# Two transformer layers on one core: chunks sorted for the experts in blocks of 3, 5, 4 and 4 instead of 4, 4, 4 and 4

## What was changed

The first block has three chunks and the second five. What follows from it, by the formulas of the constants:

| | before | after |
|---|---|---|
| pairs of expert tiles in each block (PAIRS) | 12, 12, 12, 12 | 10, 14, 12, 12 |
| first half of each block's experts (START) | 108, 172, 236, 300 | 92, 172, 236, 300 |
| halves they spread over | 64, 64, 64, 48 | 80, 64, 64, 48 |
| places in 16 halves | 12, 12, 12, 16 | 8, 14, 12, 16 |
| KMAX, the most tiles that one expert can have | 16 | 20 |

C0, the tick at which each chunk enters the cross stage, and TICKS are the same.

```diff
-BLOCKS = (4, 4, 4, 4)
+BLOCKS = (3, 5, 4, 4)
 NC = sum(BLOCKS)
```

## The computation

```python
x = x + tanh(g_xattn[0]) * L0_xattn(layernorm(x), ctx)      # attention between the 16 heads of one token
x = x + tanh(g_ffn[0]) * L0_ffn(layernorm(x))               # experts, below
x = x + tanh(g_xattn[1]) * L1_xattn(layernorm(x), ctx)      # attention within 64 tokens
x = x + tanh(g_ffn[1]) * L1_ffn(layernorm(x))               # 8 experts, top 2, and 2 shared

def L0_ffn(x_flat):                                          # W1 (8, 128, 512), W2 (8, 512, 128)
    h = mod(x_flat[:, :2].sum(axis=1).astype(int32), 8)
    sel = stack([h, mod(h + 1, 8)], axis=1)
    for e in range(8):
        w = any(sel == e, axis=1) / 2
        acc += w[:, None] * (maximum(x_flat @ W1[e] + b1[e], 0) @ W2[e] + b2[e])
```

## Baseline

| | before |
|---|---|
| median of the runs | 1273.81 us |
| profiled execution, its own time | 1265.46 us |
| its span | 1263.7 us |
| mean granted TensorE clock | 0.924 |

### One profiled run, no edit

One profiled execution on the slowest core, in us unless ns is written; L12 is line 12 of the kernel. 1 busy time (PEld: TensorE's weight loads), 2 busy tenths in 40 slices (PEclk: granted clock), 3 DMA queues, 4 the chain that ended last, 5 costly groups with the idle time before them and its releaser, 6 DMA issues.

```text
span 1263.7 us, 23900 instructions
## 1 busy us (share of the span) xinstructions
PE 1124.9 (89%) x7368; PEld 965.1 (76%) x7368; DVE 957.1 (76%) x2069; ACT 682.0 (54%) x1939; POOL 692.6 (55%) x424
## 2 busy tenths in 40 slices
PE   5579974799889998896999999999999999999998
PEld 2356552688779887785989999999788888888886
DVE  4999999899999999988546444445867777777765
ACT  4434442466566765553564555555455555555554
POOL 6889997989899998988331010101133333333311
PEclk9975555799999999898899999999999999999999
DMA  3733432888779886877675566561111111111100
GB/s 109 241 116 126 133 109 93 250 251 250 238 226 280 258 251 206 245 246 223 204 240 163 167 185 187 186 191 61 34 33 34 34 35 35 33 35 34 33 9 18
DMA packets 134840, 183.34 MB, mean 145 GB/s; under 512 B 11293, under 2 KB 69176, under 8 KB 134714
## 3 DMA queue, kind: packets, MB, share of 16 engines
q1 hardware_dynamic: 129594, 169.22, 43.3%
q0 software_dynamic: 5120, 12.59, 2.9%
HBM read 146.10 MB, written 35.66 MB: 144 GB/s over the span
## 4 chain that ended last, share of the span: by engine, by line
PE 54%; DVE 26%; POOL 8%; issue 7%; ACT 3%; DMA 0%; DVEq 0%; POOLq 0%; ACTq 0%
PE ZB L1437 7%; DVE q_sb L1044 6%; PE YB L1451 6%; PE YD L1492 5%; DVE s L1019 4%; PE ZD L1403 4%; PE ZD L1405 4%; PE ZD L1404 4%; PE YB L1492 3%; POOL prod L635 3%; POOL prod L647 3%; PE ZB L1403 2%; DVE own_prod L1008 2%; DVE own_prod L1000 2%; PE ZB L1405 2%
## 5 line engine op out<-in xcount | busy, mean ns | idle before, releaser
L772 ACT ACTIVATE hid<-ZB,w2b 128x128 f32<-128x128 f32 x768 | 217.0, 374 | 110.2 <-PE YB L1451 72.5
L635 POOL TENSOR_TENSOR prod<-q_sb,kv_sb 128x2048 f32<-128x2048 f32 x48 | 216.0, 4502 | 36.6 <-DVE q_sb L1044 27.3
L1437 PE MATMUL ZB<-bt,w1b 128*128 128x128 f32 x1536 | 213.9, 284 | 23.8 <-ACT hid L772 17.9
L647 POOL TENSOR_TENSOR prod<-s,kv_sb 128x2048 f32<-128x2048 f32 x48 | 215.2, 4504 | 9.8 <-DVE q_sb L1044 9.6
L1437 PEld LDWEIGHTS ZB<-bt,w1b 128*128 128x128 f32 x1536 | 196.0, 199 | 29.8 <-issue 28.9
L622 POOL TENSOR_TENSOR rstd<-ve,neghalf 128x4 f32<-128x4 f32 x64 | 66.4, 1037 | 266.2 <-DVE ve L962 264.9
L679 POOL TENSOR_TENSOR own_prod<-own_prod,prod 128x512 f32<-128x512 f32 x44 | 56.5, 1284 | 205.3 <-ACT prod L804 205.3
L1451 PE MATMUL YB<-w2b,hid 128*128 128x128 f32 x1024 | 142.3, 283 | 0.0
L1246 DVE TENSOR_TENSOR prod<-own_prod,ZD 128x512 f32<-128x512 f32 x102 | 70.0, 686 | 93.4 <-ACT own_prod L794 52.1
L1451 PEld LDWEIGHTS YB<-w2b,hid 128*128 128x128 f32 x1024 | 130.5, 196 | 7.3 <-ACT hid L772 0.2
L794 ACT ACTIVATE own_prod<-ZD 128x512 f32<-128x512 f32 x102 | 61.0, 598 | 97.9 <-PE ZD L1405 97.3
(11 more groups left out here) (274 smaller groups left out, 2436.7 us busy)
## 6 DMA issues: line engine op xcount, KB each, us to landing
w2b<-in_w SPq DMA_DIRECT2D x96, 516.0 KB
w1b<-in_w SPq DMA_DIRECT2D x96, 512.0 KB, 4.9
xb<-xs SPq DMA_DIRECT2D x96, 128.0 KB, 3.4
ctx_t<-in_ctx SPq DMA_DIRECT2D x24, 256.0 KB, 3.1
x2d<-x2s SPq DMA_DIRECT2D x48, 128.0 KB, 5.0
x<-in_x SPq DMA_DIRECT2D x16, 256.0 KB, 3.6
xs<-zrow SPq DMA_DIRECT2D x4, 1024.0 KB, 6.0
xrow<-in_x SPq DMA_DIRECT2D x16, 256.0 KB, 5.1
```

What stands on the lines that cost most here:

```text
L635: pool.tensor_tensor(out=prod[:, t % 2, :].rearrange("p (h e d) -> p h e d", h=HEADS, e=HEADS), in0=q.unsqueeze(2).broadcast_to([P, HEADS, ...
L647: pool.tensor_tensor(out=prod[:, (t + 1) % 2, :].rearrange("p (h d e) -> p h d e", h=HEADS, e=HEADS), in0=s0[:, t, :, :].unsqueeze(2).broa ...
L772: act.activation(hid[n % 2][:, j, k * RT:(k + 1) * RT], ZB[j // 2][:, at:at + RT], ACT.Relu, bias=w2b[t % 3][:, k, e, FJ * D + j:FJ * D + ...
L1437: last = pe.matmul(ZB[j // 2][:, at:at + RT], w1b[t % 2][:, k, e, j * P:(j + 1) * P], bt[t % 2][:, k * RT:(k + 1) * RT], start=True, stop= ...
```

## A guess before measuring

GpSimd and VectorE bound the chunks, TensorE just fitting at 12 places and bounding at 14. Second block +12 us, first block at most 3.3 us back: +9 us, 1283 us, with 8 chances in 10 for 1271 to 1297 us.

## Measured

Slower: a run takes 0.64% more time than it did.

The changed kernel takes 1280.95 us (median of four runs, 1280.38 to 1282.31); beside it the kernel before took 1273.01 us (four runs, 1271.57 to 1274.23). The ratio is 1.0064, 95% interval 1.0047 to 1.0082: slower by about 8 us. The profiled execution took 1281.28 us, its span is 1279.4 us; that of the kernel before was 1265.46 us, faster than every timed run of that kernel, and so the 15.7 us between the two spans overstate the change.

The account below looks back on a forecast made before the run.

Parts of the forecast that it names:

- dense second block: Second block's four chunks, 14 places for 12: 3.7 us more in three chunks, about 1 us in the table's; +12 us.
- 38 us of work in a chunk, nearly 40 us: Second block: 14 places at 2.0 us each give TensorE 38 us a chunk, nearly 40 with the same idle share.
- thin first block: First block's chunks, 8 places for 12: gives back at most the 3.3 us that the experts cost.
- leaves the bound to the others: First block: with 8 places TensorE has 26 us of work a chunk, so GpSimd and VectorE set the pace.
- The rival on the slow side: First block: TensorE stays at half clock, 52 us of work a chunk; over 1295 us; less weight, no own chance.
- The strongest way to the other side: Second block: TensorE's idle time absorbs most of 16 us added, first block wins 3 to 4; 1271 us, no own chance.

## Looking back

### Why the prediction was right, and which of its terms were off

The forecast was 1283 us, slower by 9; the kernel takes 1280.95 us, slower by 8. The direction and the place hold, and so does the mechanism in part; two terms are each mis-sized, one cause is missing, and that the sum came so near is luck, as the errors cancel.

**The dense second block is the main cause, as forecast, at half the size.** With 14 places (quarters of a pair of expert tiles) in 16 halves where 12 were, the four chunks that carry its experts take 152.7 us; three traces with 12 places there show 146.4, 147.3 and 146.6. With the first block's experts started later and the same dense block they took 151.3 us. That is 5 to 6 us, where 12 were forecast. The mis-sized step is TensorE's need, "38 us of work in a chunk, nearly 40 us" in all: in the chunk where it never rested it was busy 36.80 of 36.81 us. Eight more places made it busy 144.0 instead of 132.7 us over the four chunks, 1.4 us a place, where 2.0 had been taken from one place's matmuls; and its idle time shrank from 13.8 to 8.6 us, where it was assumed to stay.

**TensorE's work is only part of it.** With one matmul in eight left out of that block, the first three of these chunks fell from 114.0 to 112.4 us (110.1 before), and with a lighter load of weights as well to 111.9. The other way round, as many more matmuls in the kernel before, its loads and tables untouched, took these chunks from 110.1 to 111.9 us and the kernel to 1.0027 of its time (1.0008 to 1.0047), against 1.0064 for the change. So 1.6 to 1.8 of the 3.9 us are the matmuls, up to 0.5 the loads (traces of the same work differ by 0.2 to 0.3 us here), and some 1.8 us are left. What makes them was not isolated; the candidates are the further relus (90 to 95 records of ScalarE in a chunk instead of 82) and sums. The table of the block of five is none: it is made at 337 to 340 us, ahead of these chunks. With only the buffer and comparison sizes of a block of five, the kernel before took 146.6 us for the four chunks, so it isn't these. In the fourth chunk TensorE stood still 4.1 us ahead of the input matmuls of a pair, at a DMA share of 0.93. A wait for weights would fit, but no run shows one: three of the four traces with blocks of 4 have a pause of 2.6 to 2.9 us in that chunk at shares of 0.83 and 0.84, with lighter loads 3.2 us of it stayed, and of the 1.8 us by which that chunk was then shorter, 1.1 came in the trace with the late start too.

**The thin first block gave back almost nothing**, where up to 3.3 us were forecast. From the first scatter to that ahead of the dense block the kernel takes 292.6 us; the four traces with blocks of 4 show 292.4 to 293.7. Of four traces with the first block at 8 places three show 292.5 or 292.6 us and one 291.4. The step that failed is that TensorE "leaves the bound to the others" with 8 places. In part it does: the chunk from 243.7 us takes 34.7 us, where four traces with 12 places show 35.8 to 36.8. But the next takes 36.3 us, where they show 34.6. With so little to do TensorE runs dry while it waits for VectorE, and comes back at the lower clock just when VectorE needs its result. The timelines of TensorE and VectorE of the kernel after (the last bracket is the idle time before it):

```profile
267.59 1.06 PE L1451 MATMUL ZD<-w2b,hid 128*128 128x128 f32 x8
271.06 0.87 PE L1394 MATMUL MA<-ident,q_sb 128*128 128x128 f32 x4 [2.41 <-DVE q_sb L1052]
...
274.45 1.91 PE L1437 MATMUL ZB<-bt,w1b 128*128 128x128 f32 x8
276.16 1.91 PE L1451 MATMUL ZD<-w2b,hid 128*128 128x128 f32 x8
...
278.48 1.16 PE L1399 MATMUL MA<-ws,ot 128*128 128x128 f32 x8
279.74 0.75 DVE L1059 SCALAR_TENSOR_TENSOR xrow<-MA,tg,xrow 128x512 f32<-128x512 f32 x1 [2.92 <-PE MA L1399]
```

and its windows around the wait (last three numbers: clock, DMA share, GB/s):

```profile
264.00:269.00 5.00, 4.48 (x36) 4.13 (x35) 4.90 (x9) 3.79 (x17) 4.75 (x2) 0.95 0.56 203
269.00:274.00 5.00, 2.94 (x8) 1.96 (x9) 4.97 (x5) 1.63 (x5) 4.92 (x4) 0.73 0.28 79
274.00:279.00 5.00, 5.00 (x23) 4.42 (x22) 2.75 (x3) 3.60 (x10) 4.84 (x2) 0.59 0.01 2
279.00:284.00 5.00, 5.00 (x35) 4.29 (x34) 4.15 (x12) 0.68 (x3) 4.07 (x5) 1.00 0.77 222
```

Before the wait the clock stood at 0.95, after it at 0.59 on average over 5 us; a place's input matmuls took 1.91 us instead of 1.06, and VectorE waited 2.92 us for the L1399 matmuls behind them; all of these lie on the chain of waits. Two further traces show the same, with chunks of 36.3 us. In the one with fewer matmuls in the second block, whose work is the same up to here, TensorE waited only 1.27 us there and kept its clock, VectorE did not wait, and the chunk took 34.5 us:

```profile
271.78 0.63 PE L1394 MATMUL MA<-ident,q_sb 128*128 128x128 f32 x4 [1.27 <-DVE q_sb L1052]
...
273.74 1.05 PE L1437 MATMUL ZB<-bt,w1b 128*128 128x128 f32 x8
```

```profile
274.00:279.00 5.00, 5.00 (x35) 4.17 (x34) 4.90 (x8) 3.61 (x11) 4.89 (x3) 1.00 0.30 73
```

A fall of the clock need not cost anything: 24 us later TensorE waited 4.08 us for VectorE and its clock averaged 0.62 over the 5 us from 294 us, yet from the end of that wait (295.50 us) to the same matmuls of the next chunk (330.21 us) only 34.7 us passed. The Trainium skill, in "TensorE: Matmul & The Clock Gate", Part 1, says that "the default state is throttled, and activity releases the throttle"; the trace agrees, with 1.00 again from 279 us on. The rival on the slow side, a chunk or two wholly at half clock (over 1295 us), did not come: the clock averaged 0.85 to 0.91 in the chunks of the thin block from 209 us on. Where to start the first block hardly matters: with its experts started 16 halves later, at 10 places in 16 halves, the stretch took 293.4 us and the kernel 1282.04 us, ratio 1.0071.

**The last stage has a loss that the prediction left out.** It took everything behind the second block to keep its time, since its steps are the same. From the 34th expert pair to the end all five traces with blocks of 3 and 5 show 605.5 to 605.7 us, the four with blocks of 4 604.3 to 604.6: 1.1 us, about a seventh of the result. With the sizes of the buffers alone it took 604.6 us, 0.3 more than in the three other traces with blocks of 4; the rest stays open.

**The strongest way to the other side** was that idle time would take up the added work, 1271 us. TensorE's idle time did shrink by 5 us in the four dense chunks, but the first block's gain, on which that way also relied, came to about 1 us.

The sum by the traces is 5 to 6 us in the dense block, about 1 given back ahead of it and 1.1 behind it, 5 to 6 us; the timed difference is 7.9 us, with an interval of 6.0 to 10.4 us by the ratio. What is missing may lie between the dense block and the last stage, where the traces can't tell: halts of ScalarE make that stretch 122 to 135 us long with blocks of 4 and 128 to 133 us with blocks of 3 and 5. No run took the timed loss back clear of noise either: the ratio with fewer matmuls, 1.0044, has an interval of 1.0013 to 1.0075. Of the 15.7 us between the two profiled spans half is not the change's. A further trace of the unchanged kernel has a span of 1275.0 us, with two halts of ScalarE, 5.3 and 7.7 us, on its chain at the same instructions as the two of 6.7 and 6.6 us in the changed kernel; the first trace had been free of them.

### What to carry to other kernels

When two streams of work are interleaved by a fixed list, look at each stretch for the engine that the second stream fills. Where that engine just fits beside the others, evenly spread work is nearly free; shifting the same work from one stretch to another costs time where it gets denser (here 5 to 6 us for 11.3 us of added TensorE work, idle time taking up the rest) and wins little where it gets thinner, as another engine sets the pace there and the idle one may lose its clock. And take a second trace of the unchanged kernel before a difference between two traces is explained.

### What the runs showed of the hardware that was not expected

- ScalarE stands still for up to 7.8 us at a time without a cause in the records ("remote" in the waits, "another core or an unknown queue" in the chain, though one core runs). It shows in eight of nine traces; in all eight ahead of the copy to ut_hi near 650 us, with 5.2 to 7.8 us. The Trainium skill, in "Runtime: NRT & Kernel Launch", section "Instruction fetch mechanics", says that the sequencer fetches its next page of instructions by a DMA queue of its own. No run here shows that these halts are such fetches, and during the two long ones of the changed kernel (from 611.1 and from 648.6 us) the queues that the profile calls instruction moved no packet; their nearest ones came at 608 to 609 and 645 to 646 us. Such stretches are full of transfers, in the changed kernel 9.79 MB between 630 and 680 us, but the one trace without halts has 10.61 MB there; the cause stays open.
- A copy of 8 elements a partition on VectorE took between 0.155 and 4.58 us within one trace. The long ones ended with a multiplication of GpSimd that was running: the copy of 4.58 us ran from 518.25 to 522.83 us, and GpSimd's three multiplications from 509.31 to 522.80 us; in the kernel before copies of 1.67 and 1.69 us ended at 369.94 and 516.41 us, GpSimd's second multiplication at 369.9 and 516.4 us by the length of its three. Copies that began while GpSimd stood idle took 0.15 to 0.17 us.
- The same L1403 matmuls with 512 columns take 435 ns in the last stage in three traces with blocks of 4, and 437 to 438 ns in all five with blocks of 3 and 5; with the sizes alone they take 436 ns. The trace of the changed kernel has 314 of them, so 3 ns each would be 0.9 of the 1.1 us (an estimate).
